# Attention step of a fused cross-attention and MoE kernel: weights loaded as joined blocks, one layer norm instead of two, value and score products on array halves, and another order at the head of a step

**Trace summary.** The page is one execution under the profiler, slowest core; times in us unless marked ns, Lnnn a source line. Parts: engine busy times, 40 slices in busy tenths (PEclk is TensorE's granted clock), DMA queues, the critical chain, the costliest instruction groups (busy, mean ns, idle before and its releaser), DMA issues.

```text
span 310.9 us, 5546 instructions; the slowest of 8 cores (307.0 to 310.9 us)
## 1 busy us (share of the span) xinstructions
PE 262.2 (84%) x1684; PEld 202.2 (65%) x1684; DVE 231.3 (74%) x747; ACT 180.5 (58%) x422; POOL 167.8 (54%) x340
## 2 busy tenths in 40 slices
PE   0036678888868988899999999989999999999996
PEld 0012436556555765678878785868687868988995
DVE  5774857997987979999576989997566776766341
ACT  1102657947949775685756858595556776631310
POOL 5504999675836748491928446736527290323031
DMA  7999999995000030000000001000000000000000
GB/s 120 97 174 147 326 301 285 196 106 70 0 0 2 2 96 2 0 1 2 1 2 0 19 1 34 2 1 4 0 2 0 17 15 4 4 0 0 2 19 17
DMA packets 12797, 16.11 MB, mean 52 GB/s; under 512 B 1056, under 2 KB 9984, under 8 KB 12768
## 3 DMA queue, kind: packets, MB, share of 16 engines
q0 software_dynamic: 6336, 5.24, 14.2%
q1 hardware_dynamic: 6432, 10.51, 11.5%
HBM read 20.12 MB, written 0.52 MB: 66 GB/s over the span
## 4 chain that ended last, share of the span: by engine, by line
PE 37%; POOL 18%; DVE 14%; ACT 12%; issue 12%; DMA 5%; POOLq 0%; ACTq 0%; DVEq 0%
PE bank L1247 11%; PE bank L1332 6%; PE bank L1259 5%; DMA w_attn<-in_wvT 5%; POOL rstd L498 4%; PE bank L1206 4%; PE bank L1198 3%; DVE stats L821 3%; PE bank L1220 3%; ACT qkT L560 3%; ACT raw L568 3%; ACT raw L696 3%; POOL rstd L497 3%; POOL raw L504 2%; ACT cat L598 2%
## 5 line engine op out<-in xcount | busy, mean ns | idle before, releaser
L1206 PE MATMUL bank<-w_attn,xp 128*128 128x512 f16 x192 | 51.8, 397 | 14.6 <-DMA w_attn<-in_wvT 9.3
L462 POOL TENSOR_TENSOR act_ff<-gu,combs 128x256 f32<-128x256 f32 x28 | 20.9, 745 | 68.8 <-DVE gu L864 57.2
L1247 PE MATMUL bank<-xnT,w_up 128*128 128x128 f32 x448 | 54.2, 275 | 0.0
L1247 PEld LDWEIGHTS bank<-xnT,w_up 128*128 128x128 f32 x448 | 53.2, 192 | 0.8
L821 DVE BATCH_NORM_STATS2 stats<-raw 128x6 f32<-128x128 f32 x192 | 41.1, 278 | 9.4 <-ACT raw L568 9.4
L598 ACT ACTIVATE cat<-bank,inv_smooth 128x128 bf16<-128x128 f32 x128 | 36.3, 367 | 7.2 <-PE bank L1220 7.2
L568 ACT ACTIVATE raw<-bank 128x512 f32<-128x512 f32 x48 | 29.5, 616 | 18.7 <-PE bank L1206 12.3
L1206 PEld LDWEIGHTS bank<-w_attn,xp 128*128 128x128 f16 x192 | 18.4, 103 | 32.5 <-issue 16.5
L560 ACT ACTIVATE qkT<-bank,vec,ln_scale 128x512 f32<-128x512 f32 x48 | 38.5, 806 | 0.1
L1165 PEld LDWEIGHTS bank<-ident,raw 128*128 128x128 f32 x192 | 23.1, 141 | 20.7 <-DVE raw L831 7.7
L1332 PE MATMUL bank<-qkT 128*128 128x64 f32 x256 | 31.3, 275 | 4.8 <-ACT qkT L560 4.8
(11 more groups left out here) (132 smaller groups left out, 457.9 us busy)
## 6 DMA issues: line engine op xcount, KB each, us to landing
w_kv<-in_wkvT SPq DMA_DIRECT2D x4, 512.0 KB, 9.0
w_proj<-in_wprojT POOLq DMA_DIRECT2D x4, 512.0 KB, 18.8
w_up<-in_w1T SPq DMA_DIRECT2D x1, 1760.0 KB, 16.5
w_up<-in_w3T SPq DMA_DIRECT2D x1, 1760.0 KB, 21.1
w_down<-in_w SPq DMA_DIRECT2D x1, 1664.0 KB, 20.1
w_attn<-in_wqT POOLq DMA_DIRECT2D x2, 512.0 KB, 13.8
w_attn<-in_wqxT POOLq DMA_DIRECT2D x2, 512.0 KB, 21.5
xin<-in_x SPq DMA_DIRECT2D x4, 128.0 KB, 6.9
```

The lines of the kernel that those rows point to most:

```text
L1206: last = nc.tensor.matmul(dst, xp[:, ty, part, c, :], w_attn[:, c, at:at + BLK], start=(c == 0 and part == 0), stop=(c == KC - 1 and part ...
L1247: last = nc.tensor.matmul(dst, w_up[:, w, c, at:at + P], xnT[:, fu % 2, c, :], start=(c == 0), stop=(c == KC - 1))
```

**Starting point.**

- median of 3 runs: 314.29 us (312.44 to 314.43)
- profiled execution: 312.77 us, span of the slowest core 310.9 us (cores 307.0 to 310.9)
- TensorE, matmuls: 262.2 us busy, 84%
- VectorE: 231.3 us, 74%
- ScalarE: 180.5 us, 58%
- GpSimd: 167.8 us, 54%
- the chain that ended last: TensorE 37%, GpSimd 18%, VectorE 14%, ScalarE 12%, issue 12%, DMA 5%

**Task.**

```python
def _layernorm(x): return (x - mean(x)) / sqrt(var(x) + 1e-5)

h = _ln(_layernorm(x), ln_w, ln_b)             # two norms, one after the other
q  = _fp8_linear_pertensor(h, wq, ...)         # input divided by a scale per channel, rounded to fp8
q  = _ln(q.reshape(b, s, g, hpg, d), ...)      # 16 query heads, d = 128
k  = _ln(_fp8_linear_pertensor(h, wk, ...).reshape(b, s, g, d), ...)    # 8 key heads
v  = _fp8_linear_pertensor(h, wv, ...)
core = _gqa(q, k, v)                           # softmax(q k / sqrt(d)) v over sequences of 64
qx = _ln(_fp8_linear_pertensor(h, wqx, ...))   # the same with keys and values
kx, vx = split(cond @ w_kv_x); kx = _ln(kx)    # from the second input
xout = _gqa(qx, kx, vx)
x = x + (fp8(concat(core, xout) / proj_smooth) @ wproj) * scale
y = _layernorm(x)                              # then 8 experts (2 chosen) of width 176
x = x + moe(y) + shared(y)                     # and a shared one of width 352
```

**Change tried.**

- The attention weights, the key/value weights of the second input and the output projection lie in memory as blocks whose rows are contiguous for a partition, each attention block with a semaphore of its own; the host lays them out. The 128-row copy of the input scales is no longer loaded: the peak of each comes from `vec` by a transpose, a maximum and a small matmul on TensorE.
- The two layer norms in a row are one: variance v goes to v(1 + eps) + eps², and the second pass of statistics, power and subtraction is left out.
- Softmax times values: instead of four products of 128 rows by 256 columns with a half-zero operand, in two parts, eight of 64 rows by 128 columns, in one part, for the two sequences in two PSUM banks. The probabilities are moved by one activation instead of two.
- Scores: sixteen products with 64 stationary columns instead of eight with 128.
- Order at the head of a step: keys and first queries are projected, then the keys transposed, the second queries projected, and both queries transposed. ScalarE's order follows, and its second scaling of the values goes ahead of its normalising.

```diff
+def attn_block(j, blk):
+
+    return 4 * j + blk if j < 2 else 8 + 2 * (j - 2) + (blk - 1)
...
-        w_attn = sb("w_attn", [P, KC, ATTN_COLS], F16)
-        w_kv = sb("w_kv", [P, KC, 2048])
+        w_attn = sb("w_attn", [P, 12, KC, BLK], F16)
+        w_kv = sb("w_kv", [P, 2, 2, KC, BLK])
...
-        scale_rows = sb("scale_rows", [P, 4, H])
+        in_abs = sb("in_abs", [P, 4])
+        peak_row = sb("peak_row", [4, 1])
+        peak_rows = sb("peak_rows", [4, P])
...
-        pT = sb("pT", [P, 4, 2, P])
+        pT = sb("pT", [P, 4, P])
...
-        bank = [es.enter_context(nc.psum_tensor(f"bank{i}", [P, 512], F32)) for i in range(8)]
-        P_BANK, T_BANK, S_BANK, V_BANK, H_BANK, Y_BANK = (0, 1), (2, 3), 4, 5, 6, 7
+        banks = es.enter_context(nc.psum_tensor("bank", [P, 8, 512], F32))
+        bank = [banks[:, i, :] for i in range(8)]
+        P_BANK, T_BANK, V_BANK, S_BANK, H_BANK, Y_BANK = (0, 1), (2, 3), 4, 5, 6, 7
...
-        def values_bank(t, half):
-            return bank[Y_BANK if half and t < 2 else V_BANK]
+        VALUE_BANKS = (T_BANK[1], V_BANK)
+
+        def value_head(lc):
+            return banks[:, T_BANK[1]:V_BANK + 1, 64 * lc:64 * lc + 64]
...
-            sp.dma_start(scale_rows[:, :, :], in_rows.rearrange("p (a n) -> p a n", a=4)).then_inc(s_rows, 16)
...
-                for c0 in (512 * h, 1024 + 512 * h):
-                    sp.dma_start(w_kv[:, :, c0:c0 + BLK], wkvT[:, c0:c0 + BLK].rearrange("(c p) n -> p c n", p=P))\
-                      .then_inc(s_wkv[h], 16)
+                for v in range(2):
+                    sp.dma_start(w_kv[:, h, v, :, :], kv_blocks[2 * h + v, :, :].rearrange("p (c n) -> p c n", c=KC))\
+                      .then_inc(s_wkv[2 * h + v], 16)
...
-            sp.wait_ge(s_attn[0], 48)
-            sp.wait_ge(s_attn[1], 48)
+            sp.wait_ge(s_attn[3], 16)
             load_kv(0)
+            sp.wait_ge(s_attn[7], 16)
...
+            def load_attn(j, blk):
+                i = attn_block(j, blk)
+                pool.dma_start(w_attn[:, i, :, :], w_blocks[i, :, :].rearrange("p (c n) -> p c n", c=KC)).then_inc(s_attn[i], 16)
...
-            load_attn(0, TK, wkT, 0, 512)
-            load_attn(0, TQ, wqT, 0, 1024)
+            load_attn(0, 0)
+            load_attn(0, 1)
...
-            load_attn(0, TV, wvT, 0, 512)
...
                 if (t, j) == (-1, 0):
                     made(pool.memset(eps_head[:, :, :], P * EPS))
+                    load_attn(0, 2)
+                    load_attn(0, 3)
                 if (t, j) == (-1, 1):
-                    load_self(1)
+                    for blk in range(4):
+                        load_attn(1, blk)
                 if (t, j) == (-1, 2):
-                    load_attn(2, TX, wqxT, 0, 1024)
-                    load_attn(3, TX, wqxT, 1024, 1024)
-                if (t, j) == (0, 0):
-                    made(pool.memset(pT[:, :, :, :], 0.0))
+                    load_attn(2, 1)
+                    load_attn(2, 2)
+                if (t, j) == (-1, 3):
+                    load_attn(3, 1)
+                    load_attn(3, 2)
...
                 if has(t + 1) and j == 0:
-                    pool.wait_ge(ln1_step, by(6, t + 1, 2))
+                    pool.wait_ge(ln1_step, by(3, t + 1, 2))
                     pool.sem_inc(apart, 1)
-                    power(ln1_pow, ln_r[:, :], ln_mv[:, 1:2], 4, t + 1, 0)
-                if has(t + 1) and j == 1:
-                    pool.wait_ge(ln1_step, by(6, t + 1, 5))
-                    pool.sem_inc(apart, 1)
-                    power(ln1_pow, ln_r[:, :], ln_mv[:, 1:2], 4, t + 1, 2)
+
+                    power(ln1_pow, ln_r[:, :], ln_mv[:, 1:2], 2, t + 1, 0, 1.0 + EPS, EPS * EPS)
...
                         return
-                    act.wait_ge(pv_done, by(8, t2, 2 * j2 + half + 1))
+                    act.wait_ge(pv_done, by(4, t2, j2 + 1))
...
+                        last = act.activation(cat[:, lc, :].rearrange("p (b s) -> p b s", b=2), value_head(lc), ACT.Copy,
...
 
                 if has(t, j):
                     evac_raw(0)
+                    evac_raw(1)
                 if has(t1, j1):
                     evac_T(0)
                 if has(t, j):
-                    evac_raw(1)
+                    evac_raw(2)
                 if has(t1, j1):
                     evac_T(1)
-                if has(t, j):
-                    evac_raw(2)
-                if has(t1, j1):
                     evac_T(2)
...
-                    act.wait_ge(pv_done, by(8, t3, 2 * j3 + 2))
-                    tb = bank[T_BANK[1]][:, :].rearrange("p (g n) -> p g n", g=4)
-                    act.activation(pT[0:64, :, 0, :], tb[0:64], ACT.Copy)
-                    act.activation(pT[64:128, :, 1, :], tb[64:128], ACT.Copy).then_inc(pT_ready, 1)
+                    act.wait_ge(pv_done, by(4, t3, j3 + 1))
+                    act.activation(pT[:, :, :].rearrange("p g n -> p (g n)"), bank[T_BANK[1]][:, :], ACT.Copy).then_inc(pT_ready, 1)
...
+                scale_cat(1)
...
-                scale_cat(1)
...
-                dve.wait_ge(s_rows, 16)
-                dve.tensor_reduce(in_peak[:, :], scale_rows[:, :, :], AX.X, ALU.max, apply_absolute_value=True).then_inc(tab_step, 1)
...
                 dve.tensor_tensor(out_scale[:, :], vec[:, V_PW:V_PW + 1], vec[:, V_PI:V_PI + 1], ALU.mult).then_inc(tab_step, 1)
-                dve.wait_ge(tab_step, 3)
+
+                dve.wait_ge(abs_turned, 1)
+                dve.tensor_reduce(peak_row[:, :], bank[S_BANK][0:4, 0:P], AX.X, ALU.max).then_inc(tab_step, 1)
+                dve.wait_ge(tab_step, 2)
+                dve.tensor_copy(peak_rows[:, :], peak_row[:, :].broadcast_to([4, P])).then_inc(tab_step, 1)
+
+            def tables():
+                dve.wait_ge(peak_spread, 1)
+                dve.tensor_scalar(in_peak[:, :], bank[S_BANK][:, P:P + 4], 1e-30, None, ALU.max).then_inc(tab_step, 1)
+                dve.wait_ge(tab_step, 4)
                 dve.reciprocal(in_unit[:, :], in_peak[:, :])
...
 
                 if has(t + 1) and j == 1:
-                    dve.wait_ge(ln1_pow, by(4, t + 1, 2))
-                    dve.tensor_scalar(yln[:, :], xin[:, :], ln_mv[:, 0:1], ln_r[:, :], ALU.subtract, ALU.mult).then_inc(ln1_step, 1)
-                if has(t + 1) and j == 2:
-                    dve.wait_ge(ln1_pow, by(4, t + 1, 4))
+                    dve.wait_ge(ln1_pow, by(2, t + 1, 2))
                     dve.wait_ge(z_transposed, by(1, t, 1))
-                    dve.tensor_scalar(zln[:, :], yln[:, :], ln_mv[:, 0:1], ln_r[:, :], ALU.subtract, ALU.mult).then_inc(ln1_step, 1)
-                if has(t + 1) and j == 1:
-                    dve.wait_ge(ln1_step, by(6, t + 1, 3))
-                    dve.bn_stats(ln_stat[:, :], yln[:, :]).then_inc(ln1_step, 1)
-                if has(t + 1) and j == 1:
-                    dve.wait_ge(ln1_step, by(6, t + 1, 4))
-                    dve.sem_inc(apart, 1)
...
 
+            pe.wait_ge(in_abs_ready, 1)
+            nc.tensor.transpose(bank[S_BANK][0:4, 0:P], in_abs[:, :], ident[:, :]).then_inc(abs_turned, 1)
+            pe.wait_ge(tab_step, 3)
+            nc.tensor.matmul(bank[S_BANK][:, P:P + 4], peak_rows[:, :], ident[0:4, 0:4], start=True, stop=True)\
+              .then_inc(peak_spread, 1)
...
                     elif blk == 1:
-                        pe.wait_ge(pT_ready, by(4, t3, j3 + 1))
+                        pe.wait_ge(cat_scaled, by(8, t3, 2 * j3 + 2))
...
-                        if t == 0 and cross:
-                            pe.wait_ge(s_wkv[j - 2], 32)
-                        elif t == 0:
-                            pe.wait_ge(s_attn[j], 48)
...
                                                     start=(c == 0), stop=(c == KC - 1))
                     else:
...
+                        if t == 0:
+                            pe.wait_ge(s_attn[i], 16)
                         for c in range(KC):
                             for part in range(2):
-                                last = nc.tensor.matmul(dst, xp[:, ty, part, c, :], w_attn[:, c, at:at + BLK],
+                                last = nc.tensor.matmul(dst, xp[:, ty, part, c, :], w_attn[:, i, c, :],
                                                         start=(c == 0 and part == 0), stop=(c == KC - 1 and part == 1))
...
-                def values(half):
-                    if half == 0:
-                        pe.wait_ge(pT_ready, by(4, t2, j2 + 1))
-                        pe.wait_ge(v_ready, by(4, t2, j2 + 1))
-                        pe.wait_ge(cat_scaled, by(8, t3, 2 * j3 + 2))
-                    else:
-                        pe.wait_ge(cat_scaled, by(8, t2, 2 * j2 + (0 if t < 2 else 1)))
-                    for i in range(2):
-                        g = 2 * half + i
-                        last = nc.tensor.matmul(values_bank(t, half)[:, 256 * i:256 * i + 256], vals[:, j2, g * P:g * P + P],
```

(98 more changed lines are left out.)

49 lines of the change are left out of this document (18 added, 31 removed).

**Estimate beforehand.** Limits: weight load and quantised inputs at the start, a ring through GpSimd's power and projections in the first two tiles, TensorE later. Terms 6 + 5 + 10 + 1 = 22 us, from 314 to 292 us, range 279 to 304.

**Outcome.** The edit saved 4.7% of the run time.

The changed kernel takes 298.99 us (median of 4, 298.55 to 299.21) against 314.36 us for the kernel before on the same chip: a ratio of 0.9529, 95% interval 0.9485 to 0.9573, or some 15 us faster. Runs in which the cores of one die showed a clearly lower clock than the others are left out of all ratios, which leaves two runs of one experiment and one of another.

What follows compares the result with a forecast made beforehand.

Steps and rivals of the forecast that it cites:

- the start: Kernel start: the first projection starts 6 to 9 us sooner, of which about 6 us reach the end.
- the order at the head of a step: Head of a step: second query projection no longer behind a waiting transpose; 0.6 us for each of eight ring-bound steps, 5 us.
- the array halves: Scores and values, about 4 us a step: half of a possible 2 us overlap saving, 1 us in ten steps, 10 us.
- One norm less: At the start: one pass of subtraction, statistics and power less, estimated at 4 us.
- The step that failed: Head of a step: idle 0.92 us before a transpose waiting for ScalarE's heads, counted as 0.6 us in each of eight steps.
- TensorE bounds the later steps: After the first two tiles: TensorE itself bounds, 48.3 of 50 us busy between 200 and 250 us.
- The way in which the forecast would have turned: Sixteen steps: halves don't overlap, loads double, query transposes wait; 1.5 us a step, ending at 320 us; chance of slower 0.03.
- The term of 1 us: One activation less a step and one norm less a tile, allowed 1 us in all.

**Why the prediction was right, and where it was not.**

The kernel was forecast at 292 us in a range of 279 to 304; it takes 299.0 us. It is faster, as forecast, but by 15 us and not 22. Of the three large terms of the sum, the start was right in size, the order at the head of a step was nothing, and that for the array halves came near by two errors against each other. Below, stages are told by the median of the eight cores; a step is one of the sixteen attention steps.

- **The main cause of the measured gain** is in three parts. Ahead of the first scores 4.6 us are gained (35.1 to 30.5), 6.1 on the slowest core; in the next eight steps 5.8 us (107.5 to 101.7), from shorter score and value products; in the last stretch, behind the fourteenth scores, where TensorE has little to wait for, 2.6 us (49.1 to 46.5). The five steps between gain nothing (85.9 to 86.3). With scores on the full array again the eight steps take 3.3 us more, with values on all rows (and their second activation) 1.6 us: 4.9 of the 5.8.
- **The start: the term of 6 us was right, its reasons were not.** One norm less was put at 4 us; put back, it moves the first projection and the first scores by 2.3 us, and no later stage. The larger single part was not in the sum: the 512 KB copy of the input scales, for which VectorE waited 2.3 us and which it reduced in 1.2 us ahead of the normalised input. Loading it again makes the first scores 2.9 us later. The old layout and waits of the weights alone move the first projection by 3.8 us but the first scores by 1.5 us. The parts overlap, so their 6.7 us don't add to the 4.6.
- **The order at the head of a step: a term of 5 us that was nothing.** With the old order of projections and transposes, the kernel's ratio to the kernel before is 0.9532 against 0.9529. The step that failed read an idle time of 0.92 us before a transpose, in the first step of all, as one that stands in each of eight. In the kernel before, TensorE waited for ScalarE's heads at transposes twice in all, 1.6 us. In the changed kernel with the old order it waits 7.4 us at the transposes and 4.3 us at the scores, and the new order only moves these waits: TensorE goes past the transpose and then waits for ScalarE to empty the bank of the second query projection, 10.4 us in all, 2.8 before.
- **Array halves: the saving of a product was taken too small, and put in the wrong steps.** Of some 4 us a step 1 us was to be saved, in ten steps where TensorE bounds, and nothing in the early ones. Measured are 1.65 us a step by the products' durations (scores 1.90 to 1.15 us, values 2.06 to 1.16 us), some 1.3 us from a product's start to the next one's. Products on halves of the rows overlap: sixteen records take 1.95 us with all rows and 1.16 us with half. The Trainium skill, TensorEngine Tiling (Array Packing), section Key Properties, says that different tiles can load weights and multiply in parallel; the trace agrees, with these numbers. Put back, scores and values together cost 4.9 us in the early eight steps, nothing in the five of the middle (0.4 and 0.5 us less, one at a time), and 4.4 us behind them: 4.6 us for the scores and 3.4 us for the values at the last output projection. That these 8.0 us are near the 10 of the sum is luck, as the size of a step and the steps were both wrong. That the values count in the early steps shows in ScalarE, which stands idle for them: 0.72 us in one such step, 1.40 us with values on all rows.
- **"TensorE bounds the later steps" was the step of the argument that failed most.** It was read from a busy share of 48.3 of 50 us. The five steps between the early eight and the end, with some 1.3 us less work each, 6.5 us in all, took 86.3 us where they had taken 85.9. Twice TensorE arrived early at a down projection whose input GpSimd gives last, behind its power, heads and probabilities: it waited 1.16 and 2.19 us there, against 0.60 and 0.76 us before. After the second wait its clock was granted at 0.65 of full over 4 us, between its levels of 2.4 and 1.2 GHz, and the key projection took 3.47 us instead of 1.88. The longer waits (2.0 us) and the low clock (1.7 us, by the one core of eight on which it did not fall) are over half of the 6.9 us that are missing. Scores on the full array show the same from the other side: with them these waits are 0.98 and 0.73 us, the key projection takes 1.88 us, and the five steps together are no longer (85.9 us).
- **That these waits, with the low clock, hold the two steps was shown by a kernel that only moves this down unit** behind the next step's transposes, with no work taken out. It takes 292.9 us (ratio 0.9353, 0.9298 to 0.9408); the five steps take 80.7 us instead of 86.3; the clock stays at 1.00 between 200 and 216 us, on every core. Of the 5.6 us, 3.35 are the two waits, and 1.6 the key projection at the lower clock. Since the kernel before had 1.36 us of these waits too, the move wins more than they had grown; it was not tried in the kernel before. Most of what else is missing lies in the three steps between, which gained 1.2 us where some 4 us of work went. Which wait took it there stays open; with the old order at the head of a step they are 0.5 us shorter.
- **The way in which the forecast would have turned** (the halves don't overlap, their loads double, the shared bank makes transposes wait) did not come. Thirty-two loads and products of the scores take 1.15 us, where sixteen wide ones took 1.90, and no transpose of queries waits for scaled values in the trace. Its time of 320 us doesn't follow from its own terms: 1.5 us in sixteen steps are 24 us, and less the start's 6 us they give 332, less the order's 5 and the last 1 us too 326.
- The term of 1 us for one activation less a step and one norm less a tile was not tried alone; the norm put back changed nothing behind the start.

**What to carry to other kernels.**

A busy share near 1 (here 48.3 of 50 us) says that an engine works, not that it sets the pace: before its products are made shorter, look which other engine's chain ends last at each place where it could wait, since a shorter product may arrive early and wait. When a change moves time less than the work that it removes, list the waits that grew step by step, as a gain and a loss can hide in one sum, then move the waiting unit and nothing else. An idle time counts once for each time that it stands in the trace, and not once a step. At the start of a kernel take the loads and small reductions ahead of the first input one by one, since a one-off wait of 2 us weighs as much as 0.1 us in each of 20 steps.

**What the runs showed of the hardware that was not expected.**

- The granted clock fell at places in a kernel whose share of busy time hardly changed (84% and 85%). In the profiled execution of the kernel before it was 0.994 to 1.000 as the mean of each core, in that of the changed one 0.971 to 0.977. It fell to 0.50 between 28 and 32 us, in a stretch with waits of over 2 us ahead of it, and to 0.65 at 208 us, behind a wait of 2.19 us and 8 us with 6.1 us of work. The Trainium skill, TensorE: Matmul & The Clock Gate, section Part 1: The HAM clock gate, says that the gate is set by how busy the engine has recently been; the trace agrees in part: with the wait gone the clock at that place was 1.00 on the slowest core, but a wait as long didn't bring the fall everywhere. In the changed kernel one core of eight waited 2.21 us there and kept 1.00, and the slowest core of the kernel before waited 2.76 us at 31 us and kept it.
- Such a fall needn't be on all cores. With score products on the full array one core had a clock of 0.62 and 0.74 over 16 us and a span of 306.4 us, another 1.00 there and 298.8 us. The slowest core is the metric, so a fall on one core counts in full.
- Score products with 64 stationary columns, in turn for one half of the array's columns and the other, overlap: 32 loads and products took 1.15 us, or 36 ns each, while 16 with 128 columns took 1.90 us, 119 ns each; one after the other and in proportion to columns they would take as long as before. The rows of the loads, before and after, lie beside those of the products in time:

```profile
163.96 1.87 PEld L1332 LDWEIGHTS bank<-qkT 128*128 128x128 f32 x16
```

```profile
151.59 1.01 PEld L1315 LDWEIGHTS bank<-qkT 128*64 128x64 f32 x32 [0.17 <-issue]
```

The Trainium skill, TensorE: Matmul & The Clock Gate, Part 3: Packing small matmuls, The mechanism, has loads overlap running products only for other rows, and names loads into the background weight buffer as pulled ahead too. Here all rows were the same, and loads and products run at the same time: the trace differs from the first taken alone, and which buffer the loads went to it does not show.
